# Attention and ternary feed-forward block: the shift turned by VectorE in four groups, a lead of 14 units, the ternary weights set up in turn 0, and five sum steps divided or moved

### Which function is being tuned?

```python
x = L0_attn_embedded                                   # 16 x 512 x 128, float32
x = x + layernorm(attn(layernorm(x), Wq, bq, Wk, bk, Wv, bv, gamma, beta))
x = x + layernorm(ffn(layernorm(x), w_up, w_down))

def attn(e, ...):                                      # 16 heads of 8 columns
    q, k, v = e @ Wq.T + bq, e @ Wk.T + bk, e @ Wv.T + bv
    p = softmax(einsum('bhqd,bhkd->bhqk', q, k) / sqrt(512))
    z = einsum('bhqk,bhkd->bhqd', p * triu(ones), v)   # masked after the softmax
    return layernorm(e + z) * gamma + beta

def ternary_linear(x, w):
    w_t = sign(w) * (abs(w) > 0.5 * mean(abs(w)))
    return (x / (rms(x) + 1e-8)) @ w_t.T
def ffn(x, w_up, w_down):                              # 128 -> 512 -> 128
    return ternary_linear(gelu(ternary_linear(x, w_up)), w_down)
```

### What does the change do?

LEAD goes from 24 to 14. The shift is made in four groups of four heads; VectorE turns each in blocks of 32 x 32, and four transfers put the blocks into DRAM in order. TensorE's transpose and ScalarE's copy of the shift are gone. The ternary weights are made in slots 2 to 16 of turn 0 with the misc PSUM buffer, and no longer at slot -56. The query rows of batch 0 are loaded apart from the key rows. Value buffers are cleared at slot -78. Of the sixteen sum steps of a turn, three are divided over their two slots, and two come behind the score unit and not ahead of it. x1 shares the tile of z, and the output that of t_sb (those lines are left out here).

```diff
-LEAD = 24
+LEAD = 14
...
-SETUP = -56
+HALVED = (2, 10, 26)
+LATE = (0, 6)
...
-        shift = [sb(f"shift{g}", [P, 2, H // 2, T], BF16) for g in range(2)]
-        shiftT = [sb(f"shiftT{g}", [2 * (H // 2) * T, P], BF16) for g in range(2)]
+        shift = [sb(f"shift{g}", [P, 2, 4, T], BF16) for g in range(4)]
+        shift_b = [sb(f"shift_b{g}", [P, 32], BF16) for g in range(4)]
...
-            def rows_in(b):
-                wait(sp, sm["parts_stored"], 12 * DMA * (b + 1))
-                wait(sp, sm["scoresT_ready"], UNITS * (b - 1))
-                for which, rows in ((0, q_rows), (1, k_rows)):
-                    for hp in range(2):
-                        sp.dma_start(rows[b % 2][TILE * hp:TILE * hp + ROWS, :, :],
-                                     part_dram[which].rearrange("(r hp) k q -> hp k r q", hp=2)[hp]
-                                     ).then_inc(sm["rows_loaded"], DMA)
+            def rows_in(b, which):
+                wait(sp, sm["parts_stored"], 12 * DMA * (b + 1) if b else 6 * DMA * (which + 1))
+                if which == 0:
+                    wait(sp, sm["scoresT_ready"], UNITS * (b - 1))
+                rows = (q_rows, k_rows)[which]
+                for hp in range(2):
+                    sp.dma_start(rows[b % 2][TILE * hp:TILE * hp + ROWS, :, :],
+                                 part_dram[which].rearrange("(r hp) k q -> hp k r q", hp=2)[hp]
+                                 ).then_inc(sm["rows_loaded"], DMA)
 
             def shift_out(b, g):
-                wait(sp, sm["shift_copied"], 2 * b + g + 1)
-                wait(sp, sm["shift_loaded"], 4 * DMA * b + 2 * DMA * (g - 1))
-                sp.dma_start(shift_dram[g].rearrange("c h (t q) -> (c h t) q", t=T),
-                             shiftT[g][:, :]).then_inc(sm["shift_stored"], DMA)
-                wait(sp, sm["shift_stored"], 2 * DMA * b + DMA * (g + 1))
+
+                wait(sp, sm["shift_turned"], 4 * b + g + 1)
+                wait(sp, sm["shift_loaded"], 8 * DMA * b + 2 * DMA * (g - 3))
+                for a in range(4):
+                    sp.dma_start(shift_dram[g].rearrange("c h (t a i) -> (c h t) a i", t=T, a=4)[:, a, :],
+                                 shift_b[g][32 * a:32 * a + 32, :]).then_inc(sm["shift_stored"], DMA)
+                wait(sp, sm["shift_stored"], 16 * DMA * b + 4 * DMA * (g + 1))
                 for hp in range(2):
                     r = TILE * hp + ROWS
-                    sp.dma_start(q_rows[b % 2][r:r + 2, 4 * g:4 * g + 4, :],
+                    sp.dma_start(q_rows[b % 2][r:r + 2, 2 * g:2 * g + 2, :],
                                  shift_dram[g].rearrange("c (r hp) q -> hp c r q", hp=2)[hp]
...
-                if due(n, -32) is not None:
-                    rows_in(due(n, -32))
-                if due(n, -6) is not None:
-                    shift_out(due(n, -6), 0)
-                if due(n, 10) is not None:
-                    shift_out(due(n, 10), 1)
+                if due(n, -54) == 0:
+                    rows_in(0, 0)
+                if due(n, -44) == 0:
+                    rows_in(0, 1)
+                for g, at in enumerate((-7, 1, 9, 17)):
+                    if due(n, at) is not None:
+                        shift_out(due(n, at), g)
+                if due(n, -30) is not None and due(n, -30) > 0:
+                    rows_in(due(n, -30), 0)
+                    rows_in(due(n, -30), 1)
...
-            def setup_ff():
-                pe.wait_ge(sm["ones_made"], 1)
+            def setup_sums():
+                take_misc(sm["thr_done"], 1)
                 pe.wait_ge(sm["abs_done"], 1)
-                nc.tensor.matmul(sums[:, 0:2], ones[:, :], ff_abs[:, 0, :], start=True, stop=True
+                nc.tensor.matmul(misc[:, 0:2], ones[:, :], ff_abs[:, 0, :], start=True, stop=True
                                  ).then_inc(sm["abs_summed"], 1)
-                pe.wait_ge(sm["ternary_done"], 2)
-                for n in range(2):
-                    for t in range(FT):
-                        last = nc.tensor.transpose(ring[0][:, n, t * P:(t + 1) * P],
-                                                   ff_nat[:, n, t * P:(t + 1) * P], ident[:, :])
+
+            def setup_turn(n):
+                take_misc(sm["ffT_copied"], n + 1)
+                pe.wait_ge(sm["ternary_done"], n + 1)
+                for t in range(FT):
+                    last = nc.tensor.transpose(misc[:, t * P:(t + 1) * P], ff_nat[:, n, t * P:(t + 1) * P], ident[:, :])
                 last.then_inc(sm["ffT_done"], 1)
...
-                if s % 16 == 0:
-                    wait(pe, sm["shift_loaded"], 4 * DMA * b + 2 * DMA * (s // 16 + 1))
+                if s % 8 == 0:
+                    wait(pe, sm["shift_loaded"], 8 * DMA * b + 2 * DMA * (s // 8 + 1))
...
-            def sum_step(b, w):
+            def sum_step(b, w, half):
...
+                if half == 0:
...
+                else:
+                    wait(pe, sm["masked"], UNITS * b + 2 * w + 2)
...
+                    last.then_inc(sm["summed"], 1)
+
+            def whole_step(b, w):
+                sum_step(b, w, 0)
+                sum_step(b, w, 1)
...
-            def shift_transpose(b, g):
-                take_misc(sm["shift_copied"], 2 * b + g + 1)
-                wait(pe, sm["shift_lo"], 2 * b + g + 1)
-                nc.tensor.transpose(misc[0:64, 0:64].bitcast(BF16), shift[g][:, :, :, :].rearrange(
-                    "p c h t -> p (c h t)"), ident16[:, :]).then_inc(sm["shift_ready"], 1)
...
-                if step_at(n) and step_at(n)[2] == 1:
-                    sum_step(step_at(n)[0], step_at(n)[1])
+                if step_at(n):
+                    b, w, half = step_at(n)
+                    pair = (n - half) % UNITS
+                    if pair in HALVED:
+                        sum_step(b, w, half)
+                    elif half == 1 and pair not in LATE:
+                        whole_step(b, w)
...
+                if step_at(n) and step_at(n)[2] == 1 and (n - 1) % UNITS in LATE:
+                    whole_step(*step_at(n)[:2])
...
-                if n == SETUP:
-                    setup_ff()
+                if n == 4:
+                    setup_sums()
+                for k, at in enumerate((12, 16)):
+                    if n == at:
+                        setup_turn(k)
...
+            def setup_copy(n):
+                act.wait_ge(sm["ffT_done"], n + 1)
+                dst = (upT[:, :], downT[:, :, :].rearrange("p t d -> p (t d)"))[n]
+                nc.scalar.copy(dst, misc[:, :]).then_inc(sm["ffT_copied"], 1)
...
-            def shift_copy(b, g):
-                wait(act, sm["shift_ready"], 2 * b + g + 1)
-                wait(act, sm["shift_stored"], 2 * DMA * b + DMA * (g - 1))
-                nc.scalar.copy(shiftT[g][:, :], misc[0:64, 0:64].bitcast(BF16)).then_inc(sm["shift_copied"], 1)
...
             def split_shift(b, g):
-                wait(dve, sm["max_done"], UNITS * b + UNITS // 2 * (g + 1))
-                wait(dve, sm["shift_ready"], 2 * b + g - 1)
-                nc.vector.tensor_tensor(shift[g][:, 0], neg_max[:, 8 * g:8 * g + 8, :], neg_max[:, 8 * g:8 * g + 8, :],
+                wait(dve, sm["max_done"], UNITS * b + 8 * (g + 1))
+                nc.vector.tensor_tensor(shift[g][:, 0], neg_max[:, 4 * g:4 * g + 4, :], neg_max[:, 4 * g:4 * g + 4, :],
                                         ALU.max).then_inc(sm["shift_hi"], 1)
-                wait(dve, sm["shift_hi"], 2 * b + g + 1)
-                nc.vector.tensor_tensor(shift[g][:, 1], neg_max[:, 8 * g:8 * g + 8, :], shift[g][:, 0],
+                wait(dve, sm["shift_hi"], 4 * b + g + 1)
+                nc.vector.tensor_tensor(shift[g][:, 1], neg_max[:, 4 * g:4 * g + 4, :], shift[g][:, 0],
                                         ALU.subtract).then_inc(sm["shift_lo"], 1)
-                wait(dve, sm["shift_lo"], 2 * b + g + 1)
+
+            def turn_shift(b, g):
+                wait(dve, sm["shift_lo"], 4 * b + g + 1)
+                wait(dve, sm["shift_stored"], 16 * DMA * b + 4 * DMA * (g - 3))
+                nc.vector.transpose(shift_b[g][:, :], shift[g][:, :, :, :].rearrange("p c h t -> p (c h t)")
+                                    ).then_inc(sm["shift_turned"], 1)
...
-                if due(n, -9) is not None:
-                    split_shift(due(n, -9), 0)
-                if due(n, 7) is not None:
-                    split_shift(due(n, 7), 1)
+                for g, at in enumerate((-7, 1, 9, 17)):
+                    if due(n, at) is not None:
+                        split_shift(due(n, at), g)
+                        turn_shift(due(n, at), g)
...
-                    setup_ff()
-                if n == 0:
+                if n == 2:
+                    setup_abs()
+                if n == 5:
+                    setup_threshold()
+                for k, at in enumerate((6, 12)):
+                    if n == at:
+                        setup_compare(k)
```

(106 more changed lines are left out.)

### What did one profiled run look like?

One profiled execution on the slowest core, in us unless ns is written; L12 is line 12 of the kernel. 1 busy time (PEld: TensorE's weight loads), 2 busy tenths in 40 slices (PEclk: granted clock), 3 DMA queues, 4 the chain that ended last, 5 costly groups with the idle time before them and its releaser, 6 DMA issues.

```text
span 1033.3 us, 24458 instructions
## 1 busy us (share of the span) xinstructions
PE 856.9 (83%) x9197; PEld 367.1 (36%) x9197; DVE 806.4 (78%) x1489; ACT 757.6 (73%) x1043; POOL 649.7 (63%) x1217
## 2 busy tenths in 40 slices
PE   3347888899998989998999989899989998888844
PEld 1102333343433334343434333343434343333322
DVE  2478988979797979889797979798897969794321
ACT  2204777888888888888888888888888887878742
POOL 5412547577766667676777666676767767455752
PEclk9998999999999999999999999999999999999976
DMA  3345343425134251525152342516251423300000
GB/s 99 83 96 87 84 84 84 84 56 108 47 96 82 64 114 54 109 69 94 54 108 49 98 81 63 114 54 115 63 93 53 94 55 79 49 13 23 23 4 17
DMA packets 100646, 74.92 MB, mean 73 GB/s; under 512 B 8488, under 2 KB 100392, under 8 KB 100520
## 3 DMA queue, kind: packets, MB, share of 16 engines
q1 hardware_dynamic: 100528, 73.36, 32.5%
HBM read 39.19 MB, written 34.08 MB: 71 GB/s over the span
## 4 chain that ended last, share of the span: by engine, by line
PE 59%; ACT 18%; issue 11%; DVE 5%; POOL 4%; DMA 2%; SPq 1%; POOLq 0%; ACTq 0%; DVEq 0%
PE sums L380 12%; ACT probs L591 11%; PE ring L341 10%; PE ring L355 8%; PE misc L439 6%; PE ring L365 6%; PE sums L389 5%; PE sums L384 4%; ACT xr L513 2%; DVE neg_max L682 2%; ACT a_out L513 2%; PE misc L417 2%; PE misc L412 2%; PE misc L423 1%; PE misc L451 1%
## 5 line engine op out<-in xcount | busy, mean ns | idle before, releaser
L682 DVE TENSOR_REDUCE neg_max<-ring 128x2 f32<-128x1024 f32 x512 | 619.0, 1216 | 117.1 <-PE ring L355 110.7
L591 ACT ACTIVATE probs<-ring 128x1024 f32<-128x1024 f32 x512 | 512.2, 1022 | 150.0 <-PE ring L341 146.0
L877 POOL TENSOR_SCALAR_AFFINE_SELECT diag<-probs 128x256 f32<-128x256 f32 x512 | 209.5, 410 | 285.9 <-ACT probs L591 263.9
L355 PE MATMUL ring<-k_rows,q_rows 48*128 48x512 bf16 x1024 | 202.1, 393 | 86.3 <-ACT probs L591 70.1
L341 PE MATMUL ring<-q_rows,k_rows 50*128 50x512 bf16 x1024 | 199.1, 387 | 7.8 <-DVE neg_max L682 6.5
L380 PE MATMUL sums<-probs,v_one 128*32 128x512 f32 (+3 forms) x2048 | 192.4, 448 | 0.6 <-DVE sums_t L734 0.3
L389 PE MATMUL sums<-probs,v_one 128*32 128x128 f32 (+2 forms) x1536 | 118.3, 380 | 0.0
L355 PEld LDWEIGHTS ring<-k_rows,q_rows 48*128 48x128 bf16 x1024 | 50.1, 95 | 155.3 <-ACT probs L591 115.5
L384 PE MATMUL sums<-diag,v_only 128*32 128x128 f32 x2048 | 103.4, 274 | 1.3 <-POOL diag L877 1.3
L341 PEld LDWEIGHTS ring<-q_rows,k_rows 50*128 50x128 bf16 x1024 | 49.1, 93 | 154.6 <-issue 104.0
L384 PEld LDWEIGHTS sums<-diag,v_only 128*32 128x32 f32 x2048 | 65.3, 110 | 77.1 <-issue 45.3
(11 more groups left out here) (116 smaller groups left out, 1016.4 us busy)
## 6 DMA issues: line engine op xcount, KB each, us to landing
part_dram<-parts SPq DMA_DIRECT2D x192, 128.0 KB, 2.4
q_rows<-part_dram SPq DMA_DIRECT2D x32, 384.0 KB, 5.9
k_rows<-part_dram SPq DMA_DIRECT2D x32, 384.0 KB, 10.0
x_in<-in_L_attn_embedded_dram SPq DMA_DIRECT2D x16, 256.0 KB, 3.1
xn_dram<-xn SPq DMA_DIRECT2D x16, 256.0 KB, 2.4
xn_res<-xn_dram SPq DMA_DIRECT2D x16, 256.0 KB, 2.9
x_res<-in_L_attn_embedded_dram SPq DMA_DIRECT2D x16, 256.0 KB, 2.9
out_dram<-o_sb SPq DMA_DIRECT2D x16, 256.0 KB, 2.3
```

The source lines that it names most:

```text
L355: last = nc.tensor.matmul(ring_of("max", b, u)[:, hp, :], q_rows[b % 2][r:r + ROWS, pair, qt * P:(qt + 1) * P], k_rows[b % 2][r:r + ROWS, ...
L591: nc.scalar.activation(probs[s % RING][:, :, :], ring_of("score", b, s)[:, :, :], ACT.Exp, scale=INV_SQRT_S).then_inc(sm["exp_done"], 1)
L682: nc.vector.tensor_reduce(neg_max[:, 2 * (u // T):2 * (u // T) + 2, u % T], ring_of("max", b, u)[:, :, :], AX_X, ALU.max, negate=True).the ...
L877: nc.gpsimd.affine_select(out=diag[s % RING][:, :, :], in_=probs[s % RING][:, :, kt * P:(kt + 1) * P], compare_op=ALU.is_ge, fill=0.0, bas ...
```

### How long did it take before?

| | before |
|---|---|
| median of 3 runs | 1034.9 us (1032.29 to 1035.83) |
| the profiled execution | 1035.03 us, span 1033.3 us |
| TensorE matmul busy | 856.9 us (83%) |
| VectorE busy | 806.4 us (78%) |
| ScalarE busy | 757.6 us (73%) |
| GpSimd busy | 649.7 us (63%) |
| chain that ended last | PE 59%, ACT 18%, issue 11%, DVE 5%, POOL 4%, DMA 2% |
| parts_out to DRAM, issue to landing | 2.4 us median |
| key rows back from DRAM | 10.0 us median |
| out, issue to landing | 2.3 us median |

### Faster or slower?

Run time stayed within half a per cent, up by 0.36%.

The changed kernel takes 1037.57 us (median of 20 runs, 1034.99 to 1041.9) against 1034.19 us for the kernel before (20 runs, 1032.29 to 1037.48): the ratio is 1.0036, 95% interval 1.0025 to 1.0048. It is slower, by about a third of a per cent. The profiled execution has a span of 1037.8 us, 4.5 us over that of before. The median of the kernel with all sum steps whole leaves out one execution, of 4279.54 us; it was the profiled one, so no trace of that kernel is used.

The account below looks back on a forecast made before the run. Stages add up, with TensorE busy 90% and VectorE 87% while both unit kinds run together. About -18 us at the ends and -12 us in the turns gave 1005 us, 8 chances in 10 between 987 and 1021 us.

Parts of the forecast that it names:

- turn 0: Ternary work, some 8 us of VectorE time, moved into turn 0, where VectorE has little slack: +5 us.
- the last turn: At the end, ten slots move from scores alone (1.43 us each) to both unit kinds together (1.75 us, with gelu): +6 us.
- The ends: Start, turn 0 and last turn together: savings before and in the lone max units, less work coming back, about -18 us.
- the ten max units that no longer run alone: At the start, between first max unit and first score unit: ten fewer max units alone, 12 us saved.
- The ternary setup: Serial setup on VectorE before the first max unit: moving it away saves about 13 us.
- the query rows loaded while key parts were still made: Setup before the first max unit: loading query rows while key parts are still made saves about 4 us.
- The turns: Inside each turn: 0.8 us saved, -12 us in all, with VectorE's 13% of slack capping the gain.
- a sum step divided or moved: In each turn, ScalarE gets its scores earlier, at most 0.6 us a pair where nothing else ends last.
- The price of the shift on VectorE: In each turn, the shift's copy leaves ScalarE but VectorE gains about 1.4 us of small instructions.
- The rival: Shift transfers late behind part stores; TensorE stalls 2 to 3 us a turn, 1045 us; slower by over 0.3%: 0.07.

### Why was the prediction wrong?

The prediction was 1005 us (987 to 1021), clearly faster, and the kernel came out at 1037.57 us, 0.36% slower.

**Main cause of the outcome.** The change wins 28 us before turn 0 (the first exponential starts at 61.9 us and not 89.6), and two side effects of its new places in the turn eat most of that. First, the third of the four shift groups is stored behind six stores of other data in the same issue queue, and these wait for a row load; with those six stores put behind the shift group the kernel took 1027.06 us. Second, the first shift group is now split while GpSimd does a 1.27 us addition, and VectorE's 0.17 us subtraction then takes 1.18 us, on an engine that sets the pace in that part of the turn; with the addition one slot later the kernel took 1026.8 us. With both edits it took 1013.29 us against 1034.52 us for the kernel before, 24.3 us less than the changed kernel. Turn 0 (+8.3 us) and the last turn (+3.8 us) took the rest and more; against them stand only some 5 us that the turns from 1 to 14 gain once both effects are gone (by the trace of the run with both edits).

**The ends: right in sum.** Some 18 us were forecast for the start, turn 0 and the last turn together. Measured in the profiled executions: 14.0 us up to the first max unit and 13.8 us for the ten max units that no longer run alone, less 8.3 us in turn 0, 3.8 us in the last turn and 0.4 us behind it, 15.3 us net. The terms were off more than the sum, so that it came near is in part luck: turn 0 was put at +5 us, the last turn at +6 us (ten slots at 1.75 us for 1.43 us give 3.2 us, and the rest was put on the gelu). What makes up the 8.3 us of turn 0 is not shown. The ternary setup was put at 13 us because it held VectorE that long in the trace of before. Put back ahead of turn 0 in the changed kernel (1042.9 us), it moved the first max unit by 5.6 us only. The work was 8.5 us long in that run, since 5 us of the 13 had been VectorE standing beside GpSimd, some 3.5 us beside its memsets and the rest beside the work that they had pushed back: one instruction on two elements a partition took 2.20 us before and 0.18 us in that run. The other 8 us of the earlier start come from what moved with it: those memsets, now ahead of the ternary slot, and the query rows loaded while key parts were still made. These two were not tried apart.

**The turns: the step that failed.** The prediction took 0.8 us a turn off, 12 us in all, because a sum step divided or moved "lets ScalarE have its scores earlier", and its sum held nothing for a late shift transfer or for a held-up VectorE instruction. Turns 1 to 14 became 19.8 us longer instead. The gain was nearly absent: with all sum steps whole and in their old place the kernel took 1040.13 us, so all five of them are worth about 2.6 us, under 0.2 us a turn, and by the intervals perhaps nothing. Slots 0 to 2 sum to the same in both traces (4.81 and 4.80 us), so what is saved in one slot there is lost in the next.

**The price of the shift on VectorE was half of what it is.** It was put at 1.4 us a turn. The three instructions of a shift group take 56.1 us in all (15.6 + 27.0 + 13.5) where the two of before took 12.5 us, 2.7 us a turn more, and 0.8 us of that is the first group's subtraction standing until GpSimd's addition is done (with the addition one slot later all subtractions together took 14.8 us for 27.0). The prediction counted how long the instructions are when nothing runs beside them: four times 0.56 us, less twice 0.38 us, is 1.5 us. In most turns two more are stretched beside other GpSimd instructions, one in the third group to 0.47 us and one in the second to 0.38 us. It never asked which GpSimd instruction would be running at slots 25, 1, 9 and 17.

**The rival was named and given too little.** The strongest way to the other side was told as shift transfers that come late behind part stores in the same queue, at 2 to 3 us a turn and 1045 us. That mechanism is there, at 6.2 us in turn 1 and 0.4 us a turn from turn 2 to 14. By its own sum (5 us of stores and 9 us of shift transfers in 12 us) the wait was due, and 0.07 was too small a chance. It also missed why the stores are late at all: the same change calls the rows back two slots later and behind a shift group, so that the stores, ready at 423.4 us in the turn that was read, waited until 430.9 us for the key rows to leave the shared DRAM buffer.

### What carries over to other kernels?

When work is moved inside a software pipeline, its price depends on what stands at the new place: list for each new slot what GpSimd runs there beside a VectorE instruction with two SBUF operands, and what stands ahead in the issue queue of its transfers, with that neighbour's own waits. A 0.2 us instruction and a group of 2 KB transfers cost 11 us each here, and moving one neighbour took each loss away: GpSimd's addition by one slot, and the part stores behind the shift transfers of the same slot. A gain at the ends of a loop is counted once and a loss inside it once a turn, so a gain of 28 us is spent by 1.75 us in each of sixteen turns.

### What was not expected of the hardware?

- A VectorE tensor_tensor of 16 elements a partition took 1.18 us beside a GpSimd tensor_tensor of 1.27 us, and 0.17 us without it. Reductions (1.21 us) and statistics (0.48 us for two) beside the same addition kept their length, and so did the subtraction inside a GpSimd power of four elements a partition (1.04 us).
- GpSimd's memsets held up VectorE as well, and an instruction that reads one SBUF operand: 2.20 us for what takes 0.18 us without them.
- Six stores of 128 KB cost the issuing sequencer 3.7 to 5.1 us, and the shift's stores behind them in that queue waited for it.
- A turn without late transfers repeats to 0.1 us (56.9 us in eleven turns before, 57.7 us in ten with the shift group first in the queue), so a difference of 0.2 us a turn can be read from two traces of such turns, where from execution to execution the whole kernel scatters by 3 to 7 us.
